# Attention plus routed experts on one core: gate logits from the un-normalized sum, one context buffer, five row buffers and another opening

## The edit

- The transposes take x1 from its row buffer as soon as it is made, and no longer the normalized row. The logits are therefore those of x1 itself: the row mean is taken off behind the sum (the sums of the gate weights, `gw_sum`, come once from a product with ones), and the row's scale is applied inside the exponentials of the expert weights. Gate weights are loaded in one transfer in natural order. `hrow` is still made and stored for the gather.
- There is one context buffer, loaded in halves by columns, where there were two; the chunks of the projection are reordered to use one half first, and projections run one tile less ahead.
- There are five row buffers where there were four.
- The opening is new: the first transfers are reordered and shared between SyncE's and ScalarE's queues, the mask is loaded in two parts, TensorE runs 56 products of ones ahead of the first projection, an exponential is run early, and the statistics of the first three rows stand between the projections.
- One step of the routing on VectorE moves from the end of one tile's round to the middle of the next, and the first expert weights are requested in other tiles.

Where the diff only replaces `% 4` by `% NX` it is left out.

```diff
@@ -132,15 +133,17 @@
         w_qk = sb("w_qk", [P, 2, CC, D], F32, a_mem)
         b_qk = sb("b_qk", [P, 2, CC], F32, a_mem)
         gw_sb = sb("gw_sb", [P, KH, E], F32, a_mem)
+        ones_f = sb("ones_f", [P, P], F32, a_mem)
+        gw_sum = sb("gw_sum", [P, E], F32, a_mem)
 
         mask_u8 = raw_g[1][:].rearrange("p k i -> p (k i)").bitcast(U8)[:, 0:TB * S].rearrange("p (j s) -> p j s", j=TB)
         mask_add = sb("mask_add", [P, TB, S], BF16, a_mem)
         kpm_u8 = sb("kpm_u8", [P, S], U8, a_mem)
         kpm_add = sb("kpm_add", [P, S], BF16, a_mem)
         both_add = sb("both_add", [P, 2, S], BF16, a_mem)
-        ctx_sb = [sb(f"ctx_sb{i}", [P, CC, S], F32, a_mem) for i in range(2)]
+        ctx_sb = sb("ctx_sb", [P, CC, S], F32, a_mem)
         qk = [sb(f"qk{i}", [P, 2, CC, S], F32, a_mem) for i in range(2)]
-        xb = [sb(f"xb{i}", [P, H], F32, a_mem) for i in range(4)]
+        xb = [sb(f"xb{i}", [P, H], F32, a_mem) for i in range(NX)]
         junk = [sb(f"junk{i}", [P, S], BF16, a_mem) for i in range(2)]
         zb = [sb(f"zb{i}", [P, S], F32, a_mem) for i in range(2)]
...
@@ -254,10 +262,11 @@
         down_out = sem("down_out")
         scattered = sem("scattered")
 
-        CONSTS = 9
+        CONSTS = 10
+        WARM = 56
         PARTS = 4
-        WEIGHT_TILES = [g for g in range(3, N) if g not in (TB, TB + 1)][0:5 * PARTS]
-        SMALL = KH
+        WEIGHT_TILES = [g for g in range(3, N) if g % 4 != 1][0:5 * PARTS]
+        SMALL = 1
 
...
@@ -276,27 +285,31 @@
         block = ctx.enter_context(nc.Block())
 
 
-        CHUNKS = [(1, 0, 0), (1, 0, 1), (1, 1, 0), (1, 1, 1), (0, 0, 0), (0, 1, 0), (0, 0, 1), (0, 1, 1)]
+        CHUNKS = [(1, 0, 0), (1, 1, 0), (0, 0, 0), (0, 1, 0), (1, 0, 1), (1, 1, 1), (0, 0, 1), (0, 1, 1)]
...
-            def load_ctx(b):
-                sp.dma_start(ctx_sb[b % 2][:], ctxT[b]).then_inc(ctx_loaded[b % 2], 16)
+            def load_ctx(b, n):
+                cols = slice(n * NH, (n + 1) * NH)
+                if b:
+                    sp.wait_ge(proj_done, 8 * b - 4 + 4 * n)
+                sp.dma_start(ctx_sb[:, :, cols], ctxT[b, :, :, cols]).then_inc(ctx_loaded[n], 16)
...
-            sp.dma_start(w_qk[:, 1], wkT).then_inc(w_loaded, 16)
-            sp.dma_start(b_qk[:, 1], bkT).then_inc(w_loaded, 16)
-            load_ctx(0)
-            sp.dma_start(w_qk[:, 0], wqT).then_inc(w_loaded, 16)
-            sp.dma_start(b_qk[:, 0], bqT).then_inc(w_loaded, 16)
+            def load_mask(js):
+                sp.dma_start(mask_u8[:, js], mask[js.start * P:js.stop * P].rearrange("(j p) s -> p j s", p=P)).then_inc(mask_loaded[js.start // 2], 16)
+
+            sp.dma_start(w_qk[:, 1], wkT).then_inc(wk_loaded, 16)
+            load_ctx(0, 0)
+            load_ctx(0, 1)
             load_x(0)
-            sp.dma_start(gates[:, 0:1], g_x.partition_broadcast(P)).then_inc(gates_loaded, 16)
-            sp.dma_start(gates[:, 1:2], g_f.partition_broadcast(P)).then_inc(gates_loaded, 16)
-            load_kpm(0)
-            sp.dma_start(mask_u8, mask.rearrange("(j p) s -> p j s", p=P)).then_inc(mask_loaded, 16)
+            load_mask(slice(0, 2))
             load_x(1)
-            for k in range(KH):
-                r = slice(k % QS * 32, k % QS * 32 + 32)
-                sp.dma_start(gw_sb[r, k // QS::2], gwT[:, k].rearrange("(q i) e -> i q e", i=32)).then_inc(small_loaded, 16)
+            load_mask(slice(2, TB))
+            sp.dma_start(gw_sb[:], gwT).then_inc(small_loaded, 16)
             load_x(2)
             load_x(3)
-            load_ctx(1)
+            load_x(4)
 
             sp.wait_ge(consts_made, CONSTS)
             for half in range(2):
                 r = slice(T + half * P, T + (half + 1) * P)
                 sp.dma_start(h_whole[r], hrow[3][:]).then_inc(rows_cleared, 16)
                 sp.dma_start(out[r, :].rearrange("t (q c) -> t q c", q=QS), hrow[3][:, :, 0:QH]).then_inc(rows_cleared, 16)
+            load_ctx(1, 0)
             for g in range(N):
                 b, j = g // TB, g % TB
-                if 1 <= g < N - 3:
-
-                    sp.wait_ge(x1_stored[(g - 1) % 4], 16 * ((g - 1) // 4 + 1))
+                if 1 <= g <= N - NX:
+
+                    sp.wait_ge(x1_stored[(g - 1) % NX], 16 * ((g - 1) // NX + 1))
                     sp.wait_ge(h_done, g)
-                    load_x(g + 3)
+                    sp.wait_ge(hT_done, g)
+                    load_x(g - 1 + NX)
                 sp.wait_ge(x1_ready, g + 1)
-                sp.dma_start(out[g * P:(g + 1) * P, :], xb[g % 4][:]).then_inc(x1_stored[g % 4], 16)
+                sp.dma_start(out[g * P:(g + 1) * P, :], xb[g % NX][:]).then_inc(x1_stored[g % NX], 16)
                 if g >= 3:
                     store_h(g - 3)
 
-                if j == 0 and b < B - 2:
-                    sp.wait_ge(proj_done, 8 * (b + 1))
-                    load_ctx(b + 2)
+                if j == 1 and b < B - 1:
+                    load_ctx(b + 1, 1)
...
@@ -398,17 +411,21 @@
 
             def turn_h(g):
 
-                pe.wait_ge(h_done, g + 1)
+                pe.wait_ge(x1_ready, g + 1)
                 if g:
                     pe.wait_ge(hT_out, g)
+                else:
+                    pe.wait_ge(proj_out, 8)
                 for k in range(KH):
-                    mm = pe.transpose(ps_t[:, k, :], hrow[g % 4][:, k // 2, k % 2 * P:(k % 2 + 1) * P], ident[:])
+                    mm = pe.transpose(ps_t[:, k, :], xb[g % NX][:, k * P:(k + 1) * P], ident[:])
                 mm.then_inc(hT_done, 1)
 
             def logits(g):
                 pe.wait_ge(hT_out, g + 1)
                 if g:
                     pe.wait_ge(chosen, g)
+                else:
+                    pe.wait_ge(gate_summed, 1)
                 for k in range(KH):
                     mm = pe.matmul(ps_l[:], hT[:, k, :], gw_sb[:, k, :], start=(k == 0), stop=(k == KH - 1))
                 mm.then_inc(logits_done, 1)
@@ -434,16 +451,23 @@
                 pe.wait_ge(chosen, N)
                 pe.matmul(ps_l[:], ones[:], taken[N % 2][:], start=True, stop=True).then_inc(counted, 1)
 
-            pe.wait_ge(w_loaded, 16 * 4)
+            pe.wait_ge(consts_made, 1)
+            for _ in range(WARM):
+                pe.matmul(ps_w[:, 0], ones[:], ones[:], start=True, stop=True)
+            pe.wait_ge(wk_loaded, 16)
             for i in range(6):
+                if i == 2:
+                    pe.wait_ge(wq_loaded, 16)
                 project(0, i)
             scores(0)
             project(0, 6)
             scores(1)
-            project(0, 7)
             pe.wait_ge(small_loaded, 16 * SMALL)
             pe.wait_ge(consts_made, CONSTS)
-            project(1, 0)
+            for k in range(KH):
+                mm = pe.matmul(ps_l[:], ones_f[:], gw_sb[:, k, :], start=(k == 0), stop=(k == KH - 1))
+            mm.then_inc(gate_sums, 1)
+            project(0, 7)
             for g in range(N + 4):
                 if 2 <= g < N + 2:
                     positions(g - 2)
@@ -451,8 +475,8 @@
                     places(g - 4)
                 if 1 <= g <= N:
                     turn_h(g - 1)
-                if g + 1 + TB < N:
-                    project((g + 1) // TB + 1, (g + 1) % TB)
+                if g + TB < N:
+                    project(g // TB + 1, g % TB)
                 if 1 <= g <= N:
                     logits(g - 1)
                 if g + 2 < N:
@@ -519,7 +543,15 @@
 
         @block.scalar
         def _(s):
-            s.wait_ge(w_loaded, 16 * 4)
+            s.dma_start(b_qk[:, 1], bkT).then_inc(bias_loaded, 16)
+            s.dma_start(w_qk[:, 0], wqT).then_inc(wq_loaded, 16)
+            s.dma_start(b_qk[:, 0], bqT).then_inc(bias_loaded, 16)
+            s.dma_start(gates[:, 0:1], g_x.partition_broadcast(P)).then_inc(gates_loaded, 16)
+            s.dma_start(gates[:, 1:2], g_f.partition_broadcast(P)).then_inc(gates_loaded, 16)
+            s.dma_start(kpm_u8[:], kpm[0].partition_broadcast(P)).then_inc(kpm_loaded, 16)
+            s.wait_ge(consts_made, 1)
+            s.activation(junk[0][:, 0:P], ones[:], ACT.Exp).then_inc(table_ready, 1)
+            s.wait_ge(bias_loaded, 32)
 
             def project_out(b, i):
                 which, o, n = CHUNKS[i]
...
@@ -586,8 +616,9 @@
                     s.wait_ge(ew_done, g)
                 if g >= 2:
                     s.wait_ge(routed, g - 1)
-                s.activation(e8[:], top[u][:], ACT.Exp, bias=ntop[u][:], accum_out=e8sum[u][:])
-                s.activation(ew[u][:], lg[u][:], ACT.Exp, bias=ntop[u][:]).then_inc(ew_done, 1)
+                s.wait_ge(norm_ready, g + 3)
+                s.activation(e8[:], top[u][:], ACT.Exp, bias=ntop[u][:], scale=norm[u][:, 0:1], accum_out=e8sum[u][:])
+                s.activation(ew[u][:], lg[u][:], ACT.Exp, bias=ntop[u][:], scale=norm[u][:, 0:1]).then_inc(ew_done, 1)
 
             def first_weights(n):
 
@@ -604,20 +635,27 @@
```

(117 more changed lines are left out.)

## What the kernel has to compute

```python
# B=4, S=1024 tokens, H=1024; ctx (4,1024,256), D=256; E=64 experts, top 8, I=384, CAP=256
# 1. attention weights of ctx on itself, times the normalized x, masked; softmax; added to x
qp = einsum('bsh,oh->bso', ctx, Wq) + bq
kp = einsum('bth,oh->bto', ctx, Wk) + bk
scores = einsum('bsh,bth->bst', qp, kp) * 256 ** -0.5 * layernorm(x)
scores = where(mask[None] | key_padding[:, None, :], -inf, scores)
x1 = x + tanh(g_xattn) * softmax(scores)
# 2. mixture of experts on the normalized x1
h = layernorm(x1).reshape(4096, 1024)
probs = softmax(h @ gate_w.T)                       # 64 experts
w, sel = top_k(probs, 8);  w = w / sum(w)
# each expert takes its first 256 tokens (xin)
y = silu(xin @ wg[e]) * (xin @ wu[e]) @ wd[e]       # scattered back, times w
out = x1 + tanh(g_ffn) * y
```

## Where the time went without the edit

| | before |
|---|---|
| median of 3 runs | 1872.34 us (1871.48 to 1873.27) |
| the profiled execution | 1872.16 us, span 1870.4 us |
| TensorE busy over the span | 1792.6 us (96%) |
| VectorE busy | 1452.6 us (78%) |
| ScalarE busy | 1230.9 us (66%) |
| GpSimd busy | 1064.5 us (57%) |
| granted TensorE clock, mean of the span | 0.979 |

### Its profile

One profiled execution on the slowest core, in us unless ns is written; L12 is line 12 of the kernel. 1 busy time (PEld: TensorE's weight loads), 2 busy tenths in 40 slices (PEclk: granted clock), 3 DMA queues, 4 the chain that ended last, 5 costly groups with the idle time before them and its releaser, 6 DMA issues.

```text
span 1870.4 us, 37004 instructions
## 1 busy us (share of the span) xinstructions
PE 1792.6 (96%) x12929; PEld 1310.5 (70%) x12993; DVE 1452.6 (78%) x2529; ACT 1230.9 (66%) x1795; POOL 1064.5 (57%) x817
## 2 busy tenths in 40 slices
PE   7999986499999999999999999999999999999997
PEld 3656655377777777777777777777777777777775
DVE  3989997677777777777777777777777777777772
ACT  4989984466666666666666666666666666666662
POOL 1000000766666666666666666666666666666651
PEclk9999996799999999999999999999999999999998
DMA  6577763499999999999999999999999999999992
GB/s 222 201 236 255 254 218 146 156 311 303 301 300 300 301 302 299 302 301 300 301 299 302 302 302 299 301 302 301 300 300 302 300 301 301 302 299 301 301 288 46
DMA packets 92232, 516.96 MB, mean 276 GB/s; under 512 B 17056, under 2 KB 19616, under 8 KB 67744
## 3 DMA queue, kind: packets, MB, share of 16 engines
q1 hardware_dynamic: 46304, 357.59, 48.7%
q0 software_dynamic: 43008, 151.04, 35.0%
q10 hardware_dynamic: 2880, 7.87, 1.5%
HBM read 409.21 MB, written 107.22 MB: 276 GB/s over the span
## 4 chain that ended last, share of the span: by engine, by line
PE 89%; DVE 5%; issue 2%; ACT 1%; POOL 1%; DMA 1%; SPq 0%; POOLq 0%; DVEq 0%; ACTq 0%
PE ps_gu L476 53%; PE ps_d L485 26%; PE ps_s L395 4%; PE ps_l L413 2%; PE ps_j L384 2%; PE ps_t L405 1%; POOL xg L1085 1%; DVE zb L750 1%; DVE xb L906 1%; DVE zb L778 1%; DMA xb<-in_x 0%; PE ps_w L428 0%; PE ps_t L384 0%; DVE at L812 0%; ACT hT L579 0%
## 5 line engine op out<-in xcount | busy, mean ns | idle before, releaser
L1085 POOL DMA_INDIRECT xg<-h_rows,g_idx x512 | 727.8, 1421 | 191.0 <-issue 137.1
L476 PE MATMUL ps_gu<-xT,split_g 128*128 128x256 bf16 x4608 | 536.9, 273 | 24.1 <-DVE xT L980 24.1
L476 PE MATMUL ps_gu<-xT,split_u 128*128 128x256 bf16 x4608 | 534.9, 273 | 0.0
L476 PEld LDWEIGHTS ps_gu<-xT,split_g 128*128 128x128 bf16 x4608 | 452.0, 98 | 91.0 <-issue 24.3
L485 PE MATMUL ps_d<-split_d,act 128*128 128x512 bf16 x2240 | 494.0, 379 | 5.5 <-DVE act L969 2.2
L476 PEld LDWEIGHTS ps_gu<-xT,split_u 128*128 128x128 bf16 x4608 | 451.2, 98 | 52.5
L485 PEld LDWEIGHTS ps_d<-split_d,act 128*128 128x128 bf16 x2304 | 225.3, 98 | 260.6 <-issue 2.3
L684 ACT ACTIVATE ob<-ps_d,wcol 128x512 f32<-128x512 f32 x256 | 171.3, 687 | 345.2 <-PE ps_d L485 345.2
L1105 POOL DMA_INDIRECT out<-ob,s_idx x128 | 205.2, 1603 | 299.6 <-ACT ob L684 217.6
L975 DVE STREAM_TRANSPOSE xt<-xg 128x512 f32<-128x512 f32 x256 | 166.5, 689 | 162.6 <-DMA xg<-h_rows,g_idx 162.6
L959 DVE TENSOR_TENSOR split_d<-raw_d,split_d 128x1536 bf16<-128x1536 f32 x128 | 219.3, 1755 | 74.1 <-ACT split_d L661 74.1
(11 more groups left out here) (96 smaller groups left out, 1372.4 us busy)
## 6 DMA issues: line engine op xcount, KB each, us to landing
raw_d<-in_wd SPq DMA_DIRECT2D x63, 1536.0 KB
raw_g<-in_wg SPq DMA_DIRECT2D x62, 1536.0 KB
raw_u<-in_wu SPq DMA_DIRECT2D x62, 1536.0 KB
h_rows<-hrow SPq DMA_DIRECT2D x34, 640.0 KB, 3.5
xb<-in_x SPq DMA_DIRECT2D x32, 512.0 KB, 4.5
out<-xb SPq DMA_DIRECT2D x32, 512.0 KB, 3.2
xg<-h_rows,g_idx POOLq DMA_INDIRECT x512
ctx_sb<-in_ctxT SPq DMA_DIRECT2D x4, 1024.0 KB, 6.2
```

What stands on the lines that cost most here:

```text
L476: mm = pe.matmul(ps_gu[m][:, t, :], w[:, wi, k, m * P:(m + 1) * P], xT[u][:, k, xi, :], start=(k == 0 and (wi, xi) == (0, 0)), stop=(k == ...
L1085: p.indirect_dma_start(out=xg[u][:, g, :], out_offset=None, in_=h_rows, in_offset=bass.IndirectOffsetOnAxis(ap=g_idx[u][:, g:g + 1].bitcas ...
```

## A guess before measuring

The prediction took VectorE and TensorE, both nearly full, to bound the steady attention stage, with waits to gain in the opening. Gains of 11 + 1 + 1 = 13 us gave 1859.5 us, range 1851 to 1867.

## Measured

The edit saved 0.58% of the run time.

| | before | after |
|---|---|---|
| median of 6 runs | 1873.20 us (1871.48 to 1877.62) | 1862.86 us (1861.45 to 1865.09) |
| the profiled execution | 1872.16 us, span 1870.4 us | 1862.81 us, span 1861.1 us |
| TensorE, VectorE busy | 1792.6, 1452.6 us | 1798.2, 1455.2 us |
| ScalarE, GpSimd busy | 1230.9, 1064.5 us | 1235.6, 1064.8 us |
| granted TensorE clock, mean | 0.979 | 0.980 |

The ratio of after to before is 0.9942, 95% interval 0.9929 to 0.9955: 10 us less. No engine has less to do; TensorE has the 56 products of ones and the sums of the gate weights more. The gain is waiting.

The account below looks back on a forecast made before the run.

Parts of the forecast that it names:

- three terms: Forecast gains of 11 us in the opening, 1 us over the steady tiles and 1 us at the attention stage's end.
- 11 us for the opening: Start of the attention stage: some 9 us from order and 2 us from the slow projections.
- 1 us for the steady tiles: Steady attention tiles: VectorE and TensorE nearly full, so freeing the transposes from the normalized row gains 1 us in all.
- 1 us for the end of the stage: Last attention tiles: transposes queue on TensorE behind VectorE's one-hot work, whose order hardly changes; 1 us allowed.
- 9 from order: Opening: scaled scores about 4 us earlier, first x1 about 6.5 us behind them instead of 11.6; some 9 us together.
- slow first projections: Opening: first projection costs 3.78 us where a later one costs 1.72; about 2 us counted for the slow ones.
- one window: Attention stage, 160 to 260 us: VectorE busy 97.12 us of 100 and TensorE 96.48, read as both nearly full.
- freeing the transposes buys little: Attention tiles: transposes no longer waiting for the normalized row gain little per tile, 1 us in all.
- The correction of the logits: VectorE's routing in each tile: a one-element mean correction replaces a copy, with the same VectorE passes remaining.
- The feared loss: All 32 tiles: shorter projection lead and one context buffer cost 0.5 us each, about 1875 us; slower given 0.03.

## Afterwards

### Why the prediction held, and where its parts were off

The forecast was 1859.5 us with a range of 1851 to 1867, 13 us less than before; the kernel takes 1862.86, 10.3 us less than the 1873.20 measured beside it. The direction and the main source were right. None of its three terms came out at its size: 11 us for the opening was 7.7, 1 us for the steady tiles was 3.4 (a late row of 4.7 that the prediction didn't look for, less 1.3 of new work), and 1 us for the end of the stage was nothing. That the total fell within 3 us is in part luck: the late row made up for much of what the opening missed.

**The main cause is the opening, and a second one is a late row load that the change removed.** With the old opening put back alone the kernel took 1870.71 us instead of 1862.86, and the token table, VectorE's last step of the attention stage, came at 322.64 us instead of 314.96: 7.7 us. How the opening's parts (order and queues of the transfers, statistics between the projections, mask in two parts, early exponential) share this was not measured, but for the products of ones below. With the kernel before changed only so that a row load is issued ahead of a context load, it took 1869.07 us against 1873.23, ratio 0.9974 (0.9964 to 0.9983), and the tile of 13.04 us became one of 8.34. The kernel after has no such tile either, and not for its fifth row buffer: with four, tile 9 still took 8.34 us. VectorE's extra work takes back 1.3 us: with the logits copied plainly and the maximum not scaled the table came at 313.64 us. The kernel with the old opening has this extra work too, so the sum is 7.7 + 4.7 - 1.3, that is 11.1 us, against 10.4 at the table. The 0.7 us between them stay unassigned; each figure is from one trace, and from tile 23 on the lead between two traces swings by more than that, as the clock falls at different times.

**The opening was foreseen, at 11 us; it gave 7.7.** The prediction took the first x1 as the mark. That step was close: scaled scores 4.3 us earlier (said: 4), x1 behind them by 6.87 us (said: 6.5), x1 9.1 us earlier in all (said: 9 from order). The 2 us that were added on top for the slow first projections aren't there: these projections stand ahead of the scaled scores, whose 4.3 us already hold what they gave. What failed besides is the step from the first tile to the whole. x1 of tile 1 needs the third score product, and ahead of it TensorE's program still has the new product of the gate weights' sums (1.73 us), the last projection of batch 0, ScalarE's copy, and the first projection of batch 1. x1 of tile 1 came 6.1 us earlier, and about that lead lasts: 6.1 us at the transposes of tile 9. A second limit shows in the chain: the first row's load takes from 2.60 to 13.02 us, and ScalarE's program has its sum ahead of the third projection's copy. The first projection started only 1.1 us earlier, 6.94 for 8.08 us; before, it waited for five transfers, and not for six as the prediction had it.

**The slow first projections, said to be worth 2 us, are not shown to be.** Without the products of ones the first projection took 3.60 us instead of 1.96, the second 1.72; x1 of tile 0 came 1.5 us later, of which 1 us is a later landing of the context in that execution; the table moved by 0.2 us and the median by 1.7, 1864.56 us. The products are worth between 0 and 2 us.

**The steady tiles were said to give 1 us, because both engines are full. That step missed the late row.** The prediction rested on one window, 160 to 260 us, with TensorE at 96.48 us of 100. Its missing 3.5 us lie behind 225 us, in the last tiles, and the late row is not in it at all: it lies in 100 to 140 us, where TensorE is busy 37.25 us of 40 at a clock of 0.96. There stood a transfer issued at 112.79 us behind 1 MB, landed at 121.8, a wait of 3.67 us of ScalarE, one of 2.75 of TensorE, and then score products of 5.35 us instead of 3.65, with the granted clock at 0.67 over 125 to 130 us: 2.75 us of waiting and 1.7 of slower products make 4.45 of the 4.7. The Trainium skill, page "DMA: Bandwidth & Descriptors", section "Queues, rings and completion order", says that on each DMA engine the descriptors of one issuing queue are taken in ring order; the traces agree, since the same row load issued ahead of the context load landed 4.5 us after its issue instead of 9.0, and its sum ran at 118.96 us without a wait. The Trainium skill's page "TensorE: Matmul & The Clock Gate", section "HAM oscillation — how this bites in real kernels", says of a kernel with long waits for transfers that such a wait brings the half clock back, so that the work behind it starts at that clock. The trace agrees that the half clock follows, with 1.7 us more in one set of score products behind 2.75 us of waiting. It differs in where the half clock starts: the granted clock was still 1.00 in 125 to 126 us, and 0.50 only from 127 us on, so the logits' products right behind the wait ran at the full one.

**That freeing the transposes buys little was right, for the reason given.** With the transposes made to wait for the normalized row again the kernel took 1860.29 us, no more than with them free. They stand behind score products on TensorE (at tile 0 the normalizing was done 0.14 us ahead of their start), and their copy on ScalarE stands behind the normalizing anyhow. The end of the stage only kept its lead (10.8 us at tile 10, 10.6 at the last transposes, 10.4 at the table): the 1 us that was given to it didn't come.

**The correction of the logits was taken to be as cheap as the copy; it is not quite.** The prediction called it one element; it is a product and a sum over the 64 logits of each token, 275 ns where the copy took 218. The scaled maximum takes 204 ns for 140. Together that is 0.12 us a tile. Before, VectorE needed 8.17 us in most tiles, less than TensorE's 8.33; after, it needs 8.30 and 9.0 in one tile of eight, 8.39 on average, which is more. With the two steps made short again tiles 8 to 16 lay 8.35 us apart. The feared loss through the shorter lead of the projections and the single context buffer, 0.5 us a tile, didn't come: tiles grew by 0.05.

### What to carry to other kernels

When an opening is rearranged, follow the lead to the second and third tile, through the program order of the engine that paces them; the first result alone overstates it. In a stage that looks full, look at all of it and list the start of one instruction per tile: one tile of 13 us among tiles of 8.3 is a gain that averages hide. In an in-order queue put the small load that is needed soon ahead of the large one that is needed late, and when two engines are within 2% of each other, add up the small instructions of the second one before moving work onto it.

### What the runs showed of the hardware that was not expected

- A wait of 2.75 us of TensorE was followed by a stretch at 1.2 GHz (granted clock 0.50 in 127 to 130 us), and the tile cost about 2 us more than the wait itself: it was 4.7 us longer than the usual 8.34. With the row in time the clock stayed at 2.4 GHz there.
- A scale taken from a tensor instead of none makes ScalarE's small exponentials longer: 425 ns for 333 (128x64), and 392 for 300 (128x8).
- The first projection without products ahead of it took 3.60 us and the second 1.72; in the kernel before they took 3.78 and 2.86. So one is slow in the one trace and two in the other, while the profile gives a granted clock of 1.00 over 8 to 12 us in both.
